# Subtraction to GpSimd, feed-forward steps spread over slots, and one output product split over two slots

### Which function is being tuned?

```python
x = L0_attn_x                                   # [8, 256, 128]
xn = layernorm(x)
x = x + attn_with_void_token(xn, ...) + ffn(xn, ...)

def ffn(x):
    for i in range(6):                          # DEPTH
        # 16 heads of 64, window 32 with one window of look-back; q and k are
        # l2-normalised, scaled and rotated; softmax over 64 keys
        x = attn_layer(shift_tokens(x), Wqkv[i], q_scale[i], k_scale[i], Wo[i]) + x
        # layernorm, x @ W1 + b1, a * gelu(gate), @ W2 + b2
        x = ffn_layer(shift_tokens(x), ln_g[i], ln_b[i], W1[i], b1[i], W2[i], b2[i]) + x
    return x
```

### Which lines change?

`trail_state` moves from VectorE to GpSimd, behind L468 of the slot. ScalarE's `gate(p, 1)` moves from the end of slot 17 of a pair to the middle of slot 18; TensorE's `value(p, 0)` and `value(p, 2)` move from `early` to `late` of their slots, and VectorE's `hidden(p, 0)` and `hidden(p, 2)` one slot on. The norm's intermediate product is kept in PSUM bank 7 and no longer written to `rlog`. The output product of the first batch of a pair is done in two accumulated parts: columns 0 to 3 of 8 in `late(7)`, the rest in `early(8)`.

```diff
--- before.py
+++ after.py
@@ -452,6 +452,13 @@
             pool.memset(hT[2 * WIN:3 * WIN, 2, :, 1:N + 1], 1.0).then_inc(S["cleared"], 1)
             pool.wait_ge(S["cleared"], 1)
 
+            def trail_state(i):
+
+                pool.wait_ge(S["xh_set"], i + 1)
+                pool.tensor_tensor(xl[:, i % 2, :], xs[:, i % B, 0:N], xh[:, i % 2, :].bitcast(F32), ALU.subtract).then_inc(S["xl_set"], 1)
+
+            trail_state(0)
+
             def body(s):
                 n = s
                 if group(n):
@@ -467,6 +474,9 @@
                     pool.wait_ge(S["inv_set"], n + 1)
                     pool.tensor_tensor(p2, p2, rinv[:, n % 2, :].unsqueeze(2).to_broadcast([P, TT * HG, 2 * WIN]),
                                        ALU.mult).then_inc(S["pn_set"], 1)
+                i, g = divmod(s, NG)
+                if group(s) and g == 3 and i + 1 < ITERS:
+                    trail_state(i + 1)
                 n = s
                 if group(n):
                     k = n % 2
@@ -631,6 +641,9 @@
                     if n >= VALUE_RING:
                         wait_windows(act, n - VALUE_RING)
                     act.activation(v[:, n % VALUE_RING].rearrange("p t n -> p (t n)"), PS[:, 2, :], ACT.Copy).then_inc(S["v_set"], 1)
+                p = pair(s, 18)
+                if p is not None:
+                    gate(p, 1)
                 n = s - 4
                 if group(n):
                     act.wait_ge(S["pt_mm"], n + 1)
@@ -680,7 +693,6 @@
                 p = pair(s, 17)
                 if p is not None:
                     gate(p, 0)
-                    gate(p, 1)
                 j = pair(s, 13)
                 if j is not None:
                     act.wait_ge(S["f_xc"], j + 1)
@@ -812,12 +824,6 @@
             slots(g_body)
             residual(B - 1)
 
-            def trail_state(i):
-
-                dve.wait_ge(S["xh_set"], i + 1)
-                dve.tensor_tensor(xl[:, i % 2, :], xs[:, i % B, 0:N], xh[:, i % 2, :].bitcast(F32), ALU.subtract).then_inc(S["xl_set"], 1)
-
-            trail_state(0)
             dve.wait_ge(S["rot_set"], DEPTH)
             ROT = TT * 2 * DH
 
@@ -866,12 +872,12 @@
                 if group(n):
                     wait(dve, "ssm_set", n)
                     dve.tensor_reduce(ss[:, :], sq.rearrange("p (u d) -> p u d", d=DH), AX_X, ALU.add).then_inc(S["ss_set"], 1)
-                p = pair(s, 18)
+                p = pair(s, 19)
                 if p is not None:
                     hidden(p, 0)
-                p = pair(s, 19)
-                if p is not None:
                     hidden(p, 1)
+                p = pair(s, 20)
+                if p is not None:
                     hidden(p, 2)
                 p = pair(s, 21)
                 if p is not None:
@@ -879,15 +885,12 @@
                 p = pair(s, 22)
                 if p is not None:
                     update(2 * p + 1)
-                i, g = divmod(s, NG)
-                if group(s) and g == 3 and i + 1 < ITERS:
-                    trail_state(i + 1)
                 j = pair(s, 15)
                 if j is not None:
                     dve.wait_ge(S["f_rsq"], j + 1)
-                    dve.scalar_tensor_tensor(out=rlog, in0=PS[:, 7, :], scalar=1e-5, in1=rsq, op0=ALU.add, op1=ALU.mult).then_inc(S["f_n2"], 1)
+                    dve.scalar_tensor_tensor(out=PS[:, 7, :], in0=PS[:, 7, :], scalar=1e-5, in1=rsq, op0=ALU.add, op1=ALU.mult).then_inc(S["f_n2"], 1)
                     dve.wait_ge(S["f_n2"], j + 1)
-                    dve.scalar_tensor_tensor(out=rsq, in0=rlog, scalar=-1.5, in1=r0, op0=ALU.add, op1=ALU.mult).then_inc(S["f_rs"], 1)
+                    dve.scalar_tensor_tensor(out=rsq, in0=PS[:, 7, :], scalar=-1.5, in1=r0, op0=ALU.add, op1=ALU.mult).then_inc(S["f_rs"], 1)
                     dve.wait_ge(S["f_rs"], j + 1)
                     dve.scalar_tensor_tensor(out=xn, in0=PS[:, 4, :], scalar=vector(j // 4, 0), in1=rsq, op0=ALU.mult, op1=ALU.mult).then_inc(S["f_xn"], 1)
                 n = s - 3
@@ -1094,16 +1097,18 @@
                     last = pe.matmul(PS[rows, bank, 0:N + 1], weights[:, rows], data[:, c:c + N + 1], start=first, stop=final, skip_group_check=True)
                 return last
 
-            def attend(f):
-                pe.wait_ge(S["o_set"], NG * (f + 1))
-                pe.wait_ge(S["ld_wo"], 16 * (f // B + 1))
-                wait(pe, "f_xn", f // 2)
-                wait(pe, "f_x1", f)
-                if f % 2 == 1:
-                    wait(pe, "f_h", 3 * (f // 2 - 1) + 2)
-                for c in range(2 * NG):
+            def attend(f, c0, c1):
+                pe.wait_ge(S["o_set"], NG * f + c1 // 2)
+                if c0 == 0:
+                    pe.wait_ge(S["ld_wo"], 16 * (f // B + 1))
+                    wait(pe, "f_xn", f // 2)
+                    wait(pe, "f_x1", f)
+                    if f % 2 == 1:
+                        wait(pe, "f_h", 3 * (f // 2 - 1) + 2)
+                for c in range(c0, c1):
                     last = skewed(4, wo[:, c, :], oT[:, f % 2, c, :], c == 0, c == 2 * NG - 1)
-                last.then_inc(S["f_y"], 1)
+                if c1 == 2 * NG:
+                    last.then_inc(S["f_y"], 1)
 
             def hidden(p, half, c, bank, name):
                 c0, n = FCH[c]
@@ -1140,11 +1145,11 @@
                 for at in (8, 12):
                     j = pair(s, at)
                     if j is not None:
-                        attend(2 * j + at // 12)
+                        attend(2 * j + at // 12, 0 if at == 12 else 4, 2 * NG)
                 j = pair(s, 16)
                 if j is not None and j % 4 == 0:
                     l = j // 4
-                    pe.wait_ge(S["f_n2"], j + 1)
+                    pe.wait_ge(S["f_rs"], j + 1)
                     pe.wait_ge(S["ld_w1"], 16 * (l + 1))
                     for half in range(2):
                         for c, (c0, n) in enumerate(FCH):
@@ -1158,11 +1163,9 @@
                 p = pair(s, 18)
                 if p is not None:
                     gate(p, 2)
-                    value(p, 0)
                 p = pair(s, 19)
                 if p is not None:
                     value(p, 1)
-                    value(p, 2)
                 p = pair(s, 21)
                 if p is not None:
                     project_hidden(2 * p)
@@ -1175,9 +1178,18 @@
                     pe.matmul(PS[:, 4, :], centre_neg[:, :], x1[:, j % 2, :, 0:N], start=True, stop=True).then_inc(S["f_xc"], 1)
 
             def late(s):
+                j = pair(s, 7)
+                if j is not None:
+                    attend(2 * j, 0, 4)
                 p = pair(s, 17)
                 if p is not None:
                     gate(p, 1)
+                p = pair(s, 18)
+                if p is not None:
+                    value(p, 0)
+                p = pair(s, 19)
+                if p is not None:
+                    value(p, 2)
                 j = pair(s, 14)
                 if j is not None:
                     pe.wait_ge(S["f_sq"], j + 1)
```

More of the change, by code:

```diff
@@ L868, in body @@
                     dve.tensor_reduce(ss[:, :], sq.rearrange("p (u d) -> p u d", d=DH), AX_X, ALU.add).then_inc(S["ss_set"], 1)
-                p = pair(s, 18)
+                p = pair(s, 19)
                 if p is not None:
                     hidden(p, 0)
-                p = pair(s, 19)
+                    hidden(p, 1)
+                p = pair(s, 20)
                 if p is not None:
-                    hidden(p, 1)
                     hidden(p, 2)
```

### What did one profiled run look like?

How to read it: one execution, slowest core, us unless ns; L and a number is a source line. 1 busy time by engine, 2 the same in 40 slices (tenths; PEclk the granted TensorE clock), 3 DMA queues, 4 the chain that set the end, 5 groups by cost and what they waited for, 6 DMA issues and landing times. The chain is left out here.

```text
span 2059.7 us, 55276 instructions
## 1 busy us (share of the span) xinstructions
PE 1891.5 (92%) x21082; PEld 1309.6 (64%) x21082; DVE 1432.5 (70%) x2253; ACT 1460.4 (71%) x2832; POOL 1376.0 (67%) x1877
## 2 busy tenths in 40 slices
PE   7999987999999999999999999999999999999996
PEld 2444445766666666766667676666667666777663
DVE  4423327778787877877787777778787877777773
ACT  2433346787878778787877878787887878787863
POOL 3212118878777777777777777778777777777770
PEclk9956789999999999999999999999999999999998
DMA  4100002322223322232222232222222222232220
GB/s 109 33 4 5 8 5 68 71 61 64 62 63 74 77 54 63 64 72 69 66 67 58 63 75 71 61 62 63 69 66 59 59 55 59 67 72 55 59 54 21
DMA packets 155267, 118.84 MB, mean 58 GB/s; under 512 B 41706, under 2 KB 153982, under 8 KB 155006
## 3 DMA queue, kind: packets, MB, share of 16 engines
q1 hardware_dynamic: 155006, 115.31, 23.9%
HBM read 18.72 MB, written 1.05 MB: 10 GB/s over the span
## 5 line engine op out<-in xcount | busy, mean ns | idle before, releaser
L460 POOL TENSOR_TENSOR arena<-arena 128x1024 f32<-128x1024 f32 x192 | 454.8, 2369 | 132.3 <-DVE arena L862 132.1
L489 POOL TENSOR_TENSOR arena<-arena,rn 128x512 f32<-128x512 f32 x384 | 392.5, 1043 | 26.0 <-issue 0.8
L468 POOL TENSOR_TENSOR arena<-arena,rinv 128x512 f32<-128x512 f32 x192 | 200.3, 1043 | 175.8 <-DVE rinv L900 171.5
L855 DVE TENSOR_TENSOR arena<-PS,rot 128x512 f32<-128x512 f32 x384 | 246.9, 684 | 75.4 <-ACT arena L622 74.7
L622 ACT ACTIVATE arena<-PS 128x512 f32<-128x512 f32 x384 | 220.4, 595 | 105.0 <-PE PS L1199 100.4
L1241 PEld LDWEIGHTS PS<-arena 128*64 128x64 f32 x6144 | 200.0, 138 | 117.4 <-ACT arena L640 56.0
L1088 PE MATMUL PS<-ident,arena 128*128 128x128 f32 x1536 | 232.9, 274 | 21.6 <-ACT arena L627 20.5
L640 ACT ACTIVATE arena<-PS 64x512 f32<-64x512 f32 x384 | 225.5, 587 | 36.4 <-PE PS L1222 34.1
L862 DVE TENSOR_TENSOR arena<-PS,rot 128x512 f32<-128x512 f32 x384 | 245.2, 679 | 0.0
L1241 PE MATMUL PS<-arena 128*64 128x64 f32 x6144 | 217.9, 224 | 28.0 <-ACT arena L640 27.3
L920 DVE TENSOR_REDUCE rmx<-PS 128x8 f32<-128x512 f32 x192 | 129.2, 673 | 158.6 <-PE PS L1256 158.6
(11 more groups left out here) (155 smaller groups left out, 3938.7 us busy)
## 6 DMA issues: line engine op xcount, KB each, us to landing
arena<-arena SPq DMA_DIRECT2D x1152, 64.0 KB, 2.0
arena<-arena SPq DMA_DIRECT2D x576, 32.0 KB, 1.9
w_raw<-in_L_ffn_Wqkv SPq DMA_DIRECT2D x48, 192.0 KB, 2.7
wo<-in_L_ffn_Wo SPq DMA_DIRECT2D x6, 512.0 KB, 4.4
w<-in_L_ffn_W SPq DMA_DIRECT2D x6, 341.0 KB, 3.7
xs<-arena SPq DMA_DIRECT2D x2, 512.0 KB, 6.5
result<-x_tok SPq DMA_DIRECT2D x4, 256.0 KB, 2.8
x_tok<-in_L_attn_x SPq DMA_DIRECT2D x1, 896.0 KB, 5.7
```

The lines of the kernel that those rows point to most:

```text
L460: pool.tensor_tensor(t1[:, k, :], t1[:, k, :], t2, ALU.add).then_inc(S["add_set"], 1)
L468: pool.tensor_tensor(p2, p2, rinv[:, n % 2, :].unsqueeze(2).to_broadcast([P, TT * HG, 2 * WIN]), ALU.mult).then_inc(S["pn_set"], 1)
L489: pool.tensor_tensor(dst, src, norm.to_broadcast([P, TT, HG, DH]), ALU.mult).then_inc(S["qn_set"], 1)
L855: dve.tensor_tensor(t4[:, u2], qk4[:, u2], cos[:, u2].unsqueeze(2).to_broadcast([P, 2, HG, DH]), ALU.mult)
```

### What were the times without the change?

| | |
|---|---|
| median of 3 runs | 2065.68 us (2052.3 to 2083.88) |
| the profiled execution | 2061.47 us, span 2059.7 us |
| PE busy | 1891.5 us (92%) |
| DVE busy | 1432.5 us (70%) |
| ACT busy | 1460.4 us (71%) |
| POOL busy | 1376.0 us (67%) |
| eight slots from 1138.10 to 1209.10 us | 71.0 us; PE busy 66.26, DVE 55.13, ACT 56.41, POOL 54.44; granted clock 1.00 |
| slot 1 of these, a fourth group (g = 3, 1138.10 to 1145.40) | 7.30 us, PE busy 6.25 |
| slot 5 of these, a fourth group (g = 3, 1173.20 to 1182.70) | 9.50 us, PE busy 8.10 |
| PE idle in slot 4 until ACT L627 is done | 0.94 us |

### Did it help?

Run time went up by 4.6%.

The changed kernel takes 2162.79 us (median of 4 runs, 2157.59 to 2165.64) against 2065.68 us before: 4.65% slower, ratio 1.0465 with a 95% interval of 1.0372 to 1.0557. Each ratio in this document is worked out from fast runs alone, of both kernels, and so is not quite the quotient of the medians. The kernel before was run again beside the experiments: its median was 2064.7 us over 7 runs beside the first four (2038.63 to 2083.91) and 2062.6 us over 13 runs beside the last two (2048.95 to 2073.45).

A forecast was written before the change was run, and what follows sets the result against it. TensorE was taken to bound these slots; +0.6 and +2.0 us at the fourth-group slots gave +2.6 per eight slots, 24 times +62 on 2065.7, about 2128, taken as 2122 us, range 2060 to 2165.

The forecast's parts named there:

- The wait for xl in the fourth-group slot without the norm chain: GpSimd busy until L460 ends, then L463, L468 and xl: xl at about 1184.7 against 1182.73, +2.0 us.
- The norm-chain slot and the one behind it: Early half product waits for L892, TensorE 3.7 us later; next slot gives back 1.27 and 1.85 us: net +0.6 us.
- The 0.94 us saved on ScalarE would be swallowed.: ScalarE's saving one slot ahead of the fourth-group slot without the norm chain is lost in the xl wait there.
- +2.6 us per eight slots: Sum of the fourth-group slots' effects; 24 times gives +62 us, from 2065.7 to about 2128 us.
- Shading the sum from 2128 to 2122 us: Forecast lowered because the last layer has no weight split ahead of L460 and some slots have more slack.
- the last layer has more slack: Reason for the lower forecast: in the last layer no weight split stands ahead of L460 on GpSimd.
- the waits were put at 4.9 us per eight slots: TensorE's waits, with TensorE busy 66.3 of every 71.0 us; the change aimed at these waits.
- The way to the other side: VectorE relieved of 1.7 us twice, L468 no longer waits, three waits go: about 1995 us; 0.14 faster by over 2%.

The follow-up runs named there:

- the first four: Changed kernel with xl back on VectorE, 2163.46 us; product in one piece, 2190.37; xl ahead of the rinv multiplication on GpSimd, 2131.67; eight filler products, 2150.91.
- the last two: Kernel before with xl on GpSimd alone, 2225.84 us; changed kernel with xl ahead of the multiplication and half product behind the scores, 2067.3 us.

### Why the prediction had the cause and the side, but too small a loss

The main cause of the measured outcome, 2162.8 us against 2065.7 (ratio 1.0465), is program order: two things that TensorE needs in the slots of a fourth group were put behind slower chains. The low part of the state, xl, is written by GpSimd only behind the multiplication with rinv, and the early half of the output product stands ahead of the slot's scores while it waits for the norm's last step on VectorE. With xl ahead of that multiplication and the half product behind the scores, and nothing else altered, the kernel took 2067.3 us, ratio 0.998 (0.9937 to 1.0023). With xl alone put ahead it took 2131.7 us.

The prediction was 2122 us. It compared, slot by slot, when xl and the norm's last step are ready with when TensorE needs them, over the period of eight slots that repeats 24 times.

- **The wait for xl in the fourth-group slot without the norm chain** was predicted at +2.0 us per eight slots. The slot grew from 9.36 to 11.05 us: +1.7. Right in its mechanism: GpSimd goes without a wait from its add through the multiplication to xl, and TensorE waits 1.95 us for it. Xl takes 0.68 us there, as the median of 48 (0.7 was estimated; the rate of the larger add, 2.35 us for 1024 elements, gives 0.59).
- **The norm-chain slot and the one behind it** were predicted at +0.6 us together: TensorE 3.7 us later, then 1.27 us of waiting and 1.85 us of product given back. At full clock they went from 18.3 us (7.33 and 10.99, medians) to 19.0 (11.27 and 7.77): 3.9 us later, 3.2 given back, +0.7. Right, the binding wait too: it is the norm's last step (53.0 us of idle time in all), not xl.
- **The 0.94 us saved on ScalarE would be swallowed.** Right. TensorE's wait for ScalarE in the slot ahead shrank to 0.4 us, but a product of the feed-forward now waits 1.1 us for VectorE in the next slot, and xl ends later than either. The moved gate, value and hidden steps neither gain nor cost: with xl back on VectorE, the six slots other than the norm-chain slot and the one behind it take 52.6 us together, and before 52.5.
- **The step that failed is the sum: "+2.6 us per eight slots".** Measured are +3.7 us (74.9 against 71.2). The sum had no term for TensorE's clock. The granted clock fell to 0.53 for 3.65 us behind the 1.95 us wait for xl, and the slot behind it took 11.08 us where the same work took 9.51 at full clock: so in 13 of 21 periods, against one before. In 3 of 20 the norm-chain slot took 12.8 to 14.1 us instead of 11.27. Together that is about 1.2 us per period (13 x 1.57 us over 21, and 6.0 us over 20, less 1.57 over 21 before), 29 us in all, that the forecast lacked; without it the period has grown by 2.5 us, as summed.
- **Shading the sum from 2128 to 2122 us** took the wrong side. One reason given was that the last layer has more slack; there the slot that waits for xl grew by 1.7 us too (8.58 to 10.27). And the first three periods lost more than the others, not less: 16.8 us together in the profiled pair, counted from the first product of a group.
- A reading was off without effect: the waits were put at 4.9 us per eight slots, and 71.0 less 66.3 us of busy time is 4.7.
- That the extra is the clock's, and follows idleness, is shown for the slot behind the xl wait: with eight otherwise useless products done in that wait it took 9.52 us instead of 10.49. The loss was not to be had back by that: the norm-chain slot then rose from 11.57 to 12.51 us and the period stayed at 75.0.
- **The way to the other side** that the prediction named, relief of VectorE making everything arrive in time (1995 us), did not come. VectorE's relief is real (its last norm step ends 1.6 us later with xl back on it), but the multiplication with rinv still stood between GpSimd's add and xl.

Of the profiled pair's difference of 104 us, 14 us lie ahead of the first group: it started at 320.9 us after and at 307.0 before. 2.2 us of that are the change's: TensorE's wait for the first xl, which now stands behind GpSimd's memsets, is 3.35 us against 1.12. The rest is open. Five other kernels with the same first stage and the first xl at the same place started their first group at 305.3 to 311.5 us, so the code does not fix it.

### What carries over to other kernels?

Moving an operation to a less busy engine moves it behind that engine's program order: add up what stands ahead of it there, from the same start as its consumer's wait, before counting the busy time saved. The same holds for work moved forward into a gap: if it waits, everything behind it in program order waits too, so put it behind the independent work of the slot. And where a change makes TensorE idle at a place where it was busy, for 1.95 or 2.3 us here, put a term for the lower clock behind it into the range, about 1.6 us each time it happens here.

### What did the runs show of the hardware?

**VectorE's subtraction was mostly a wait.** Its 1.7 us seemed a good reason to move it. Its durations in the kernel before (ns: least, median, greatest):

```profile
L818 DVE TENSOR_TENSOR xl<-xs,xh x48: 416/1692/2371, 306.4 to 1961.5; 128x256 fp32r<-128x256 f32 x48
```

The 416 ns are those of the first one, at 306.4 us. Where it overlaps GpSimd's add it ends 0.27 to 0.30 us after the add, in all 45 of such cases, whether it began early or late in it. The other two overlap GpSimd's subtraction for the weights and end 0.28 us after that one, in 0.56 and 0.71 us.

```profile
1142.71 2.37 POOL L460 TENSOR_TENSOR arena<-arena 128x1024 f32<-128x1024 f32 x1 [0.20 <-DVE arena L862]
...
1959.79 2.37 POOL L460 TENSOR_TENSOR arena<-arena 128x1024 f32<-128x1024 f32 x1
...
1961.49 0.96 DVE L818 TENSOR_TENSOR xl<-xs,xh 128x256 fp32r<-128x256 f32 x1
```

The first add ends at 1145.08 and the subtraction that began at 1143.68 at 1145.36; the last ends at 1962.16 and its subtraction at 1962.45. The Trainium skill ("SBUF — State Buffer", SBUF: two separate sides) has a rule for it: VectorE and GpSimd share a port pair under an exclusive lock, taken by a VectorE operation with two SBUF inputs when GpSimd reads SBUF, and the loser blocks for the whole instruction. The traces agree: both operands of the subtraction lie in SBUF; VectorE operations with one operand in PSUM were not stretched beside the same add (0.69 us for the norm's steps), and the norm step with two SBUF operands took 1.24 us beside it and 0.69 without. So in both kernels xl comes behind GpSimd's add: before 0.28 us behind it, after behind the multiplication as well, 2.0 us or more behind it. Even with xl ahead of the multiplication on GpSimd the slot that waits for it takes 10.04 us against 9.36 before.

**The lost clock wanders.** The wait of 2.3 us for the norm's last step was followed by products at full clock at times (16 in 1.96 us) and at the lower clock at others (16 in 3.41 us, granted clock 0.56). The slot with that wait took over 12 us in 3 of 20 periods of the changed kernel, in 15 of 20 when the wait for xl elsewhere in the period was filled with products, and in 14 of 20 when that wait was cut to 0.95 us; the waits for xl of 0.95 us were not followed by a drop. An estimate of the loss can be taken from such rows, its place cannot.
